# Norm applications of the third stage and the copy of the values on ScalarE, the bias of the values folded into the output's bias row

**Trace summary.** One profiled execution on the slowest core, in us unless ns is written; L12 is line 12 of the kernel. 1 busy time (PEld: TensorE's weight loads), 2 busy tenths in 40 slices (PEclk: granted clock), 3 DMA queues, 4 the chain that ended last, 5 costly groups with the idle time before them and its releaser, 6 DMA issues. The chain is left out here.

```text
span 1281.6 us, 27336 instructions
## 1 busy us (share of the span) xinstructions
PE 1099.9 (86%) x8034; PEld 756.4 (59%) x8042; DVE 1066.4 (83%) x3525; ACT 746.5 (58%) x1513; POOL 296.2 (23%) x756
## 2 busy tenths in 40 slices
PE   2788888894999995487777779999999999999997
PEld 1566666673986663344444346666666666666665
DVE  5688888884886765688888879999999999999996
ACT  1444444350335552222223279999999989999996
POOL 0333344342200001523320032222222222222211
PEclk9899999996899997678888889999999999999999
DMA  6311111120102226223211201111111111111110
GB/s 187 95 54 54 59 58 56 45 75 17 42 27 81 77 82 215 92 81 95 58 52 34 66 19 38 39 44 38 44 39 44 37 45 38 44 38 47 38 47 10
DMA packets 79123, 75.29 MB, mean 59 GB/s; under 512 B 10585, under 2 KB 71538, under 8 KB 78978
## 3 DMA queue, kind: packets, MB, share of 16 engines
q1 hardware_dynamic: 74482, 64.10, 16.0%
q0 software_dynamic: 4496, 9.45, 2.4%
HBM read 42.52 MB, written 31.00 MB: 57 GB/s over the span
## 5 line engine op out<-in xcount | busy, mean ns | idle before, releaser
L1766 ACT ACTIVATE pr<-sm,nmx 128x512 f32<-128x512 f32 x512 | 355.7, 720 | 38.8 <-POOL nmx L1828 32.5
L1779 DVE CUSTOM_DVE_ANT_0 sm<-bank,mask 128x512 f32<-128x512 f32 x512 | 340.7, 684 | 35.6 <-PE bank L1716 25.0
L1735 PE MATMUL bank<-ident,pr 128*128 128x128 f32 x2048 | 319.8, 279 | 12.4 <-ACT pr L1766 7.2
L1735 PEld LDWEIGHTS bank<-ident,pr 128*128 128x128 f32 x2048 | 236.1, 141 | 121.8 <-issue 85.0
L1828 POOL TENSOR_SCALAR nmx<-mx 128x1 f32<-128x1 f32 x512 | 106.3, 208 | 409.6 <-DVE mx L1779 348.0
L1716 PE MATMUL bank<-kx,qx 72*128 72x512 bf16 x512 | 196.4, 384 | 3.1 <-PEq L1238 3.0
L1787 DVE COPY y_all<-bank 128x512 f32<-128x512 f32 x256 | 175.5, 686 | 1.4 <-PE bank L1735 1.4
L1748 ACT COPY y_all<-bank 128x512 f32<-128x512 f32 x256 | 146.1, 571 | 6.9 <-PE bank L1735 6.3
L1678 PE MATMUL bank<-y_all,vpad 128*32 128x256 f32 x2048 | 136.8, 385 | 0.9 <-DVE y_all L1787 0.9
L1345 PE MATMUL bank<-ew,x2T 128*128 128x512 f32 x128 | 81.1, 781 | 23.6 <-DVEq L1544 23.6
L1678 PEld LDWEIGHTS bank<-y_all,vpad 128*32 128x32 f32 x2048 | 53.8, 109 | 63.1 <-issue 40.1
(11 more groups left out here) (282 smaller groups left out, 1777.3 us busy)
## 6 DMA issues: line engine op xcount, KB each, us to landing
qx<-q_d SPq DMA_DIRECT2D x128, 72.0 KB
kx<-k_d SPq DMA_DIRECT2D x128, 72.0 KB
mask<-mirror_d SPq DMA_DIRECT2D x16, 448.0 KB, 9.0
q_d<-parts SPq DMA_DIRECT2D x40, 128.0 KB, 2.4
xr<-xs_d SPq DMA_DIRECT2D x72, 64.0 KB, 1.8
ys_d<-yo SPq DMA_DIRECT2D x72, 64.0 KB, 1.7
xT_d<-xT SPq DMA_DIRECT2D x8, 512.0 KB, 2.6
dec_d<-dec_bc SPq DMA_DIRECT2D x8, 512.0 KB, 2.6
```

The source lines that it names most:

```text
L1735: i = pe.transpose(bank_of(k)[:, kt * P:(kt + 1) * P], pr[:, k % 4, kt * P:(kt + 1) * P], ident[:])
L1766: nc.scalar.activation(pr[:, n % 4], sm[:, n % 4], ACT.Exp, bias=nmx[:, n % 4:n % 4 + 1]).then_inc(D["pr_ok"], 1)
L1779: nc.vector.tensor_tensor_reduce(sm[:, n % 4], banks[n % 3], mask[:, h, first:first + S], 1.0, -3e38, ALU.mult, ALU.max, mx[:, n % 4:n % 4 ...
```

**Timings so far.**

| | before |
|---|---|
| time, median of 3 runs | 1284.46 us (1283.59 to 1284.87) |
| time of the profiled execution | 1284.65 us |
| span of the profiled execution | 1281.6 us |
| busy in the span: TensorE, VectorE, ScalarE, GpSimd | 86%, 83%, 58%, 23% |
| TensorE's granted clock, mean of the span | 0.929 |
| granted clock in the 40 equal slices, tenths | 9899999996899997678888889999999999999999 |
| VectorE busy in the same slices, tenths | 5688888884886765688888879999999999999996 |
| ScalarE busy in the same slices, tenths | 1444444350335552222223279999999989999996 |

**Computes.**

```python
y = layernorm(y, ln_w, ln_b)
y = jnp.clip(jnp.einsum('ble,de->bld', y, out_proj_w), -10.0, 10.0)
x = x + layernorm(y, no_w, no_b) + experts_of_layer_0
xn = (x - mean(x)) / sqrt(var(x) + 1e-5)
q, k, v = (einsum('bse,fe->bsf', xn, W) + b for W, b in ((Wq, bq), (Wk, bk), (Wv, bv)))
attn_probs = softmax(q @ k.T / sqrt(8) * decay_mask)        # 16 heads of 8 columns
attn = einsum('bse,fe->bsf', attn_probs @ v, Wo) + bo
gate = softmax of the two largest of (xn @ gate_w.T + gate_b)   # 8 experts
out = x + attn + sum over e of gate[e] * (xn @ expert_w[e] + expert_b[e])
```

**Patch.**

`y_apply` and the four instructions of `x_apply` that write `x2n` move from VectorE to ScalarE, as one activation a tile with the reciprocal deviation as scale and minus mean times it as bias (`y_nb`, computed once for all batches, and `x_nb`, once a batch, both on VectorE). The semaphores `yn_ok` and `x2_ok` now count tiles. The copy of the values out of bank 7 moves to ScalarE too, and adds no bias: as each row's attention weights sum to one, `bv @ Wo` is added to the output's bias `bo`, the last row of `eb`. That product is made once at the start by TensorE, from a tile that GpSimd fills. The diff, without declarations of tiles and names:

```diff
@@ GpSimd, start of the stage
                 nc.gpsimd.tensor_scalar(minus_b[:], ident[:], -1.0, None, ALU.mult).then_inc(C["minus_ok"], 1)
+                nc.gpsimd.memset(bv_last[:], 0.0).then_inc(C["bv_ok"], 1)
+                pool.wait_ge(C["bv_ok"], 1)
+                pool.wait_ge(wts_c, 16 * WTS_C)
+                nc.gpsimd.tensor_copy(bv_last[:, E:E + 1], bv_col[:]).then_inc(C["bv_ok"], 1)
@@ TensorE
-                    pe.wait_ge(C["yn_ok"], b + 1)
+                    pe.wait_ge(C["yn_ok"], NT * b + NT)
...
                 def start():
+                    pe.wait_ge(C["bv_ok"], 2)
+                    pe.matmul(banks[0][0:E + 1, 0:DM], bv_last[:], w_att[:], start=True, stop=True).then_inc(C["bv_ps"], 1)
                     y_turned(0)
                     out_proj(0)
...
-                    pe.wait_ge(C["x2_ok"], b + 1)
+                    pe.wait_ge(C["x2_ok"], NT * b + NT)
@@ ScalarE
+                def y_apply(b):
+                    for t in range(NT):
+                        at = b * NT + t
+                        nc.scalar.activation(yn[:, t], y_all[:, at], ACT.Identity, scale=y_mv[:, at, 1:2],
+                                             bias=y_nb[:, at:at + 1]).then_inc(C["yn_ok"], 1)
+
+                def x_apply(b):
+                    act.wait_ge(C["nb_ok"], b + 2)
+                    for t in range(NT):
+                        nc.scalar.activation(x2n[:, t], x1[:, b * NT + t], ACT.Identity, scale=nmx.rstd[:, t:t + 1],
+                                             bias=x_nb[:, t:t + 1]).then_inc(C["x2_ok"], 1)
...
                     nc.scalar.activation(y_rs[:, 2], y_rs[:, 1], ACT.Exp, scale=-0.5).then_inc(C["ry"], 1)
+                    act.wait_ge(C["nb_ok"], 1)
+                    y_apply(0)
                     y_turned(0)
+                    y_apply(1)
                     o_rsqrt(0)
                     x_rsqrt(0)
+                    x_apply(0)
...
                     part_of_qk(b, 1)
+                    act.wait_ge(C["v_ps"], b + 1)
+                    nc.scalar.copy(v_all[:, b * NT:(b + 1) * NT].rearrange("p t d -> p (t d)"), banks[7][:]).then_inc(C["v_ok"], 1)
                     act.wait_ge(C["gwT_ps"], b + 1)
                     nc.scalar.copy(gwT[0:E], banks[6][0:E, :]).then_inc(C["gwT_ok"], 1)
                     part_of_qk(b, 2)
+                    if nxt2 is not None:
+                        y_apply(nxt2)
                     if nxt is not None:
                         x_rsqrt(nxt)
+                        x_apply(nxt)
@@ VectorE
                     own_y.now(nc.vector.tensor_tensor(y_mv[:, :, 1], y_rs[:, 3], y_rs[:, 2], ALU.mult))
-
-                def y_apply(b):
-                    own_y.base, own_y.n = b * DVE_CY + TT + 4, 0
-                    own_y.now(nc.vector.tensor_copy(y_mr[:], tiles_of(y_mv, b)))
-                    for t in range(NT):
-                        i = own_y.did(nc.vector.tensor_scalar(yn[:, t], tile_of(y_all, b, t), y_mr[:, t, 0:1], y_mr[:, t, 1:2],
-                                                              ALU.subtract, ALU.mult))
-                    own_y.after(i)
-                    dve.sem_inc(C["yn_ok"], 1)
-                    assert own_y.n == DVE_CY, own_y.n
+                    nc.vector.scalar_tensor_tensor(y_nb[:], y_mv[:, :, 0], -1.0, y_mv[:, :, 1], ALU.mult, ALU.mult).then_inc(C["nb_ok"], 1)
...
                 def x_apply(b):
-                    norm_apply(nc, dve, own1, nmx, lambda t: tile_of(x1, b, t), x2n, C["rx"], b + 1)
-                    dve.sem_inc(C["x2_ok"], 1)
+                    refined(nc, dve, own1, nmx, C["rx"], b + 1)
+                    nc.vector.scalar_tensor_tensor(x_nb[:], nmx.mv[:, :, 0], -1.0, nmx.rstd[:], ALU.mult, ALU.mult).then_inc(C["nb_ok"], 1)
...
                     y_rstd()
-                    y_apply(0)
+                    dve.wait_ge(C["bv_ps"], 1)
+                    own2.now(nc.vector.tensor_tensor(eb[:], banks[0][0:E + 1, 0:DM], eb[:], ALU.add))
...
                     x_stats(0)
-                    y_apply(1)
                     x_apply(0)
...
                     mixed(b, 0, 0)
-                    dve.wait_ge(C["v_ps"], b + 1)
-                    nc.vector.tensor_tensor(v_all[:, bass.ds(b * NT, NT)], banks[7][:].rearrange("p (t d) -> p t d", t=NT),
-                                            bv_row[:].unsqueeze(1).broadcast_to([P, NT, DM]), ALU.add).then_inc(C["v_ok"], 1)
-                    if nxt2 is not None:
-                        y_apply(nxt2)
```

More of the change, by code:

```diff
@@ L45 @@
 DVE_A1, DVE_A2 = 32, 49
-DVE_CY, DVE_C1, DVE_C2 = 5, 44, 46
+DVE_C1, DVE_C2 = 40, 46
 REGION = NB * S + P
@@ L197, in two_layers_kernel @@
         bqk = sb("bqk", [P, 2])
-        bv_row = sb("bv_row", [P, DM])
+        bv_col = sb("bv_col", [P, 1])
         gate_w = sb("gate_w", [P, E])
@@ L360, in _ @@
                 load(bqk[:, 1:2], ins["bk"])
-                load(bv_row[:], row_on_all(ins["bv"], DM))
+                load(bv_col[:], ins["bv"].rearrange("(p a) -> p a", a=1))
                 load(eb[E:E + 1], ins["bo"].rearrange("(a d) -> a d", a=1))
@@ L1242, in two_layers_kernel @@
             y_rs = wb("y_rs", [P, 4, TT])
-            y_mr = wb("y_mr", [P, NT, 2])
             yn = wb("yn", [P, NT, DI])
@@ L1253, in two_layers_kernel @@
             minus_b = wb("minus_b", [P, P], BF16)
+            bv_last = wb("bv_last", [P, E + 1])
+            y_nb = wb("y_nb", [P, TT])
+            x_nb = wb("x_nb", [P, NT])
             ffn = wb("ffn", [P, 2, 2, NT, DM])
@@ L1256, in two_layers_kernel @@
             names = ("vy", "ry", "vo", "ro", "vx", "rx", "yn_ok", "yT_ps", "yT_ok", "out_ps", "out_ok", "x2_ok", "x2T_ps", "x2T_ok", "lg_ps", "lg_ok", "sh_ok", "ex_ok", "gw_ok", "gwT_ps", "gwT_ok", "bias_ps",
-                     "bias_ok", "ex_ps", "mix_ok", "qk_ps", "qk_ok", "minus_ok", "kept", "v_ps", "v_ok",
+                     "bias_ok", "ex_ps", "mix_ok", "qk_ps", "qk_ok", "minus_ok", "bv_ok", "bv_ps", "nb_ok", "kept", "v_ps", "v_ok",
                      "own_y", "own_1", "own_2", "own_ac")
@@ L1546, in stages @@
                 def stages(b, nxt, nxt2):
-                    own2.base, own2.n = b * DVE_C2 + 1 + NB, 0
+                    own2.base, own2.n = b * DVE_C2 + 2 + NB, 0
                     dve.wait_ge(C["lg_ps"], b + 1)
```

**Outcome.** Run time went down by 1.7%.

The kernel takes 1261.94 us (median of 4 runs, 1261.67 to 1263.42) against 1284.19 us before (4 runs, 1283.59 to 1284.87): a ratio of 0.9829 (95% interval 0.9812 to 0.9846), 22.3 us less. The profiled execution after has a span of 1260.1 us, 21.5 us less than that of before.

What follows compares the result with a forecast made beforehand. VectorE was taken to set the third stage's pace; 7.4 us before the bias addition, 4.5 us for the normalization of x and 1.5 us at the stage's start sum to 13.4 us less: 1271.0 us, range 1263.0 to 1278.0.

Steps and rivals of the forecast that it cites:

- the start of the stage: Third stage's start: dropping two normalizations of y, partly hidden, was to give 1.5 us.
- the fourth stage: The last stage, after the third: claimed to stay as it is, with no gain or loss.
- VectorE sets the pace of the stage: Third stage, steady part: VectorE runs almost without a gap, about 26.8 us of it a batch.
- the first term of the sum: Between first mixing piece and bias addition: 0.9 us in six batches, 1 on two others, 1 more on the first; 7.4 us.
- the two batches without y to normalize: Third-stage batches that normalize no later y: 1 us put on them between first mixing piece and bias addition.
- The second term: Normalization of x leaving VectorE, hidden by 2.1 us of slack before the logits: 0.9 us in five batches, 4.5 us.
- The single new product and its addition: Run once, with GpSimd's two instructions: below 1 us and covered.
- The strongest way to the other side: Hand-over to ScalarE open before every batch's logits, 1.5 us in eight; bias product still late: about 1290 us; slower 0.03.

**Why the direction was right and the size wrong.**

The main cause of the 22.3 us: in each batch, VectorE mixes a first piece of the experts' outputs and later adds the bias row weighted by the gate, which TensorE computes (the bias product). Between the two, VectorE copied the values and normalized y, 2.34 us a batch, and the bias product, which shares a PSUM bank with the values, could not begin before that copy. With both moved to ScalarE the addition follows the mixing after 0.28 us of waiting. With these two moves and the normalization of x left on VectorE, the kernel took 1265.85 us against 1283.88, 18.0 us of the gain. The moves need each other: the copy alone gave 5.3 us, because VectorE still normalized y in that place, and the normalization of y alone gave 4.6 us, because VectorE then waited for the product that waited for the copy. With the normalization of y moved and the bias product written to another bank, so that it did not wait for a copy that stayed on VectorE, the kernel took 1267.07 us.

The forecast was 13.4 us less: 7.4 between a batch's logits and its bias addition, 4.5 for the normalization of x, and 1.5 at the start of the stage. In the traces the fourth stage began 23.2 us earlier: 14.6, 7.5 and 1.0 us.

- That VectorE sets the pace of the stage held: over the seven batches that are followed by another it was busy 20.8 us less, and they took 21.8 us less. Its busy time alone does not give the gain: with the normalization of y moved alone it was busy 8.7 us less, and the batches were 2.8 us shorter (in the trace of the longest of its five runs).
- The step that failed is the first term of the sum: that the bias product would come so late, held up by the gate weights that ScalarE copies for it, that the addition could move by only 0.9 us in each of six batches. The product's dependence was named rightly, but its time was read from a batch that is not like the others. In that batch, the fifth, the gate weights were copied 9.89 us after the logits, and the value products (TensorE's, with the value weights) ahead of them took 1.91 us at a granted clock of 0.50 (1.2 GHz). In the second, third, sixth and seventh batch the copy ended 8.71 to 8.73 us after the logits, and the value products took 1.05 us, at 1.00 (2.4 GHz) in the second batch. The two stretches, fifth batch and second, in the view of windows (the clock is the third figure from the end):

```profile
649.19:651.10 1.91, 1.91 (x10) 1.76 (x9) 1.88 (x8) 0.94 (x2) 0.00 (x0) 0.50 0.00 0
567.33:568.38 1.05, 1.05 (x11) 1.00 (x10) 1.01 (x5) 0.89 (x2) 0.00 (x0) 1.00 0.00 0
```

- So in the other batches the product could be done before the mixing ended, or nearly, and almost all of the 2.34 us was won: 1.9 to 2.4 us in each of the six batches, 12.5 us instead of 5.4 and an extra 1 for the first batch. In the fifth batch itself the value products took 1.05 us after the change, so about 1 us of its 1.9 came with the clock (an estimate: with the copy at 9.89 us still, the 0.9 us of the forecast were left).
- For the two batches without y to normalize 1 us was forecast, without a row. They gave 1.79 and 0.31 us. That the seventh batch, which lost only a copy of 0.69 us from VectorE, gained 1.79 shows the released wait by itself; before, it waited 1.31 us there for the product.
- The second term, 4.5 us for the normalization of x, was near, in part by chance: the move brought some 4 us on top of the other two, but by other amounts than forecast. Against the kernel that left only this normalization on VectorE, the stretch from it to the next logits is 6.5 us shorter over seven batches, and the stretch from logits to addition 2.0 us longer over eight, mostly by waits of 0.3 to 0.5 us for the projection where there had been 0.2 or less. ScalarE needed 1.65 us for four tiles, not the estimated 1.3, and this stayed hidden behind VectorE's mixing as forecast, but for waits of 0.3 to 0.6 us for the experts.
- Two of the seven batches were left out of that term because TensorE's clock is low early in the stage. Against the kernel before, the stretch from the normalization of x (after: from the new instruction that computes its bias) to the next logits shrank in all seven, by 0.7 to 1.3 us. The clock was not the same after: 0.76 and 0.81 in the first two batches before, 0.87 and 0.93 after.
- The clock is no cause by itself: with useless products in TensorE's idle stretch the kernel before ran its seven batches at 0.93 instead of 0.83 and took 1283.82 us against 1283.88. And at the same clock of 0.88 the normalization of y alone gave 4.6 us, but 17.3 with the product in another bank and 18.0 with the copy moved too. How much the higher clock of the whole change adds once VectorE's work is gone was not separated.
- The start of the stage was put at 1.5 us without a row. The first logits came 1.0 us earlier, of which 0.3 lie ahead of the stage. The single new product and its addition were forecast as covered and were not quite: VectorE waited 5.8 us for them until 506.35, because GpSimd, which fills the product's tile, began the stage only at 504.70. Most of this took the place of the wait for the first projection, which fell from 4.95 to 1.26 us, but the first clipping of a projection came at 512.98 instead of 512.36.
- The fourth stage was forecast to stay as it is. It took 1.6 us longer in the trace, and the cause is open.
- The strongest way to the other side, a hand-over that lies open before the logits in every batch, did not come: after the first batch the logits made VectorE wait only twice, 0.45 and 0.39 us.

**What to carry to other kernels.**

When an engine sets the pace, ask of each piece of its work not only how long it is but who waits for it: a short copy that frees a bank can hold a product whose result the same engine needs next, and the gain of other work taken away from that place is then swallowed until the copy goes too, or the product gets a bank of its own. Moves that look small alone can be worth more than their sum together (here 5.3 and 4.6 us alone, 18.0 together), so try them in pairs before dropping one. And read a gap from several periods of a steady loop: one batch in which TensorE was slow at the wrong place halved the main term of the forecast here.

**What the runs showed of the hardware that was not expected.**

An activation on ScalarE took longer with columns (one value a partition) as scale and bias. In the trace after, with both (groups by line and shape, 531 to 717 us: count, busy us, mean ns):

```profile
L1421 ACT ACTIVATE yn<-y_all,y_nb,y_mv 128x256 f32<-128x256 f32 x24 | 12.4, 585 | 0.0
L1427 ACT ACTIVATE x2n<-x,x_nb,nmx_rstd 128x128 f32<-128x128 f32 x28 | 11.5, 482 | 19.1 <-DVE x_nb L1536 19.1
```

One of 128x256 takes 585 ns where one without such columns, a Silu of the same shape in the kernel before, took 408. The same normalization of 128x128 takes 482 ns here and took 342 ns on VectorE. Four in a row take 1.65 us, less than four times 482 ns, so they overlap. The Trainium skill, "ScalarE: Activation LUTs", section "What ACT_TABLE_LOAD costs", gives 186 ns and 0.833 ns a column, 93 ns more for each scale or bias that is a column, and an overlap of 93 ns; by that page's figures 128x128 comes to an estimate of 479 ns and four in a row to 1.64 us. This case's trace agrees, with 482 ns and 1.65 us.
